# One chunk loop of a gated graph cell: the row-group phase moved ahead of r's products, and two engines' queues reordered to match

**Profile.** One profiled execution on the slowest core, in us unless ns is written; L12 is line 12 of the kernel. 1 busy time (PEld: TensorE's weight loads), 2 busy tenths in 40 slices (PEclk: granted clock), 3 DMA queues, 4 the chain that ended last, 5 costly groups with the idle time before them and its releaser, 6 DMA issues.

```text
span 451.9 us, 10671 instructions
## 1 busy us (share of the span) xinstructions
PE 439.5 (97%) x3200; PEld 412.4 (91%) x3200; DVE 375.9 (83%) x644; ACT 207.8 (46%) x424; POOL 259.8 (57%) x266
## 2 busy tenths in 40 slices
PE   7899999999999999999999999999999999999992
PEld 6699999999999999999999999999999999999992
DVE  6878898888889888889888888988888988888873
ACT  2355445445435445544544544544454454455441
POOL 5777777565566555756556655655655665564000
PEclk9999999999999999999999999999999999999997
DMA  5545556655645555555555554555655465555105
GB/s 110 78 77 88 86 89 89 99 89 85 91 71 87 88 92 83 92 81 74 90 90 90 89 88 76 82 87 93 89 84 85 71 94 87 90 88 84 24 14 73
DMA packets 218289, 37.49 MB, mean 83 GB/s; under 512 B 213538, under 2 KB 215204, under 8 KB 218276
## 3 DMA queue, kind: packets, MB, share of 16 engines
q1 hardware_dynamic: 205744, 23.10, 38.0%
q0 software_dynamic: 8192, 13.15, 14.5%
q10 hardware_dynamic: 4340, 1.09, 1.1%
HBM read 27.85 MB, written 13.11 MB: 91 GB/s over the span
## 4 chain that ended last, share of the span: by engine, by line
PE 95%; DVE 1%; DMA 1%; issue 1%; POOL 0%; ACT 0%; POOLq 0%; DVEq 0%
PE ps_z L660 23%; PE ps_r L660 23%; PE ps_in L660 18%; PE ps_uh L645 14%; PE ps_hn L660 8%; PE ps_r L667 5%; PE ps_in L667 2%; PE ps_z L667 1%; DMA h_nat<-in_L_rec_emb_dram,idx_all 1%; DMA items_sb<-in_r_items_dram 1%; PE ps_in L625 0%; POOL h_nat L298 0%; DVE idx_all L425 0%; PE ps_uh L608 0%; DVE oT L494 0%
## 5 line engine op out<-in xcount | busy, mean ns | idle before, releaser
L298 POOL DMA_INDIRECT h_nat<-in_L_rec_emb_dram,idx_all x256 | 257.2, 1005 | 153.4 <-PE ps_uh L645 82.4
L373 ACT ACTIVATE r_sb<-ps_r 128x400 f32<-128x400 f32 x64 | 32.3, 505 | 192.4 <-PE ps_r L667 192.4
L645 PE MATMUL ps_uh<-AT,h_nat 64*128 64x150 f32 x1024 | 83.8, 289 | 1.3 <-DMA h_nat<-in_L_rec_emb_dram,idx_all 1.3
L557 DVE SCALAR_TENSOR_TENSOR t_sb<-ps_hn,bhn_sb,r_sb 128x400 f32<-128x400 f32 x64 | 39.4, 615 | 44.4 <-ACT r_sb L373 44.4
L645 PEld LDWEIGHTS ps_uh<-AT,h_nat 64*128 64x128 f32 x1024 | 74.9, 186 | 1.5 <-DMA h_nat<-in_L_rec_emb_dram,idx_all 1.5
L533 DVE TENSOR_TENSOR u_lo<-ps_uh,u_hi 128x800 fp32r<-128x800 f32 x64 | 62.8, 981 | 0.1
L352 ACT ACTIVATE u_hi<-ps_uh 128x800 fp32r<-128x800 f32 x64 | 55.1, 861 | 0.0
L660 PE MATMUL ps_in<-u_hi,C_hi 128*128 128x400 f32 x128 | 51.0, 398 | 0.0
L382 ACT ACTIVATE n_sb<-p_sb 128x400 f32<-128x400 f32 x64 | 34.5, 539 | 31.2 <-DVE p_sb L564 31.2
L524 DVE TENSOR_TENSOR hT_lo<-hT,hT_hi 128x400 fp32r<-128x400 f32 x64 | 36.8, 575 | 12.6 <-ACT hT L343 10.9
L667 PE MATMUL ps_z<-rs_bd,v_rows 64*128 64x200 f32 x128 | 45.5, 355 | 0.0
(11 more groups left out here) (100 smaller groups left out, 989.4 us busy)
## 6 DMA issues: line engine op xcount, KB each, us to landing
out_dram<-oT SPq DMA_DIRECT2D x126, 100.0 KB
A_sq<-in_r_A_dram SPq DMA_DIRECT2D x252, 39.1 KB
h_nat<-in_L_rec_emb_dram,idx_all POOLq DMA_INDIRECT x256, 3.3
w_ih_sb<-in_L_rec_w_ih_dram ACTq DMA_DIRECT2D x1, 384.0 KB, 3.6
out_dram<-oT ACTq DMA_DIRECT2D x2, 100.0 KB
w_hh_sb<-in_L_rec_w_hh_dram ACTq DMA_DIRECT2D x1, 192.0 KB, 4.0
A_sq<-in_r_A_dram ACTq DMA_DIRECT2D x4, 39.1 KB
items_sb<-in_r_items_dram SPq DMA_DIRECT2D x1, 100.0 KB, 2.4
```

The costliest lines, as they stand in the source:

```text
L298: pool.indirect_dma_start(out=h_nat[j][:, t, :], out_offset=None, in_=emb, in_offset=bass.IndirectOffsetOnAxis(ap=idx_all[:, at:at + 1], a ...
L373: act.activation(r_sb[par][:, :], ps_r[:, 0:CT], ACT.Sigmoid).then_inc(r_made, 1)
L557: dve.scalar_tensor_tensor(out=t_sb[par][:, :], in0=ps_hn[:, 0:CT], scalar=bhn_sb[:, 0:1], in1=r_sb[par][:, :], op0=ALU.add, op1=ALU.mult) ...
L645: last = pe.matmul(uh[:, g % 2], h_nat[j][rows, g, :], AT[j // 2][rows, :, at:at + 2, 0:PART], start=True, stop=True)
```

**Timings so far.**

| quantity | value |
|---|---|
| median of 3 runs | 453.74 us |
| profiled execution, its own time | 453.73 us |
| its span | 451.9 us |
| TensorE, matmuls busy | 439.5 us (97%) |
| VectorE busy | 375.9 us (83%) |
| ScalarE busy | 207.8 us (46%) |
| GpSimd busy | 259.8 us (57%) |
| chain that ended last, by engine | PE 95%, DVE 1%, DMA 1%, issue 1% |
| ScalarE: r's sigmoid, split_u, n's tanh, mean of one | 505, 861, 539 ns |
| VectorE: t, low part of h, low part of u, mean of one | 615, 575, 981 ns |

**Computes.**

```python
hidden = emb[items]                                        # (512, 50, 128)
input_in = A[:, :, :n] @ (hidden @ w_in.T + b_in) + b_iah
input_out = A[:, :, n:] @ (hidden @ w_out.T + b_out) + b_oah
gi = concatenate([input_in, input_out], 2) @ w_ih.T + b_ih
gh = hidden @ w_hh.T + b_hh
i_r, i_i, i_n = split(gi, 3, 2); h_r, h_i, h_n = split(gh, 3, 2)
resetgate = sigmoid(i_r + h_r)                             # r
inputgate = sigmoid(i_i + h_i)                             # z
newgate = tanh(i_n + resetgate * h_n)                      # n
return newgate + inputgate * (hidden - newgate)
```

**Change tried.** On TensorE the phase on two row groups comes behind hn's products and in front of r's; r's products then end r's sum. The waits move along: the phase now waits for r_made, z_made and p_made of the chunk before right behind hn. On ScalarE the next chunk's `split_h`, `copy_h` and `split_u` stand in front of r's sigmoid, and on VectorE `split_h` and `split_u` in front of t.

```diff
 # ScalarE
+                if not (number(c) and c + 1 >= NCH):
+                    split_h(c + 1, 1 - par)
+                    copy_h(c + 1, 1 - par)
+                    split_u(c + 1, 1 - par)
+
                 act.wait_ge(r_done, c + 1)
...
                 act.activation(r_sb[par][:, :], ps_r[:, 0:CT], ACT.Sigmoid).then_inc(r_made, 1)
-                if not (number(c) and c + 1 >= NCH):
-                    split_h(c + 1, 1 - par)
-                    copy_h(c + 1, 1 - par)
-                    split_u(c + 1, 1 - par)
 # VectorE
+                if not (number(c) and c + 1 >= NCH):
+                    split_h(c + 1, 1 - par)
+                    split_u(c + 1, 1 - par)
+
                 dve.wait_ge(r_made, c + 1)
...
-                if not (number(c) and c + 1 >= NCH):
-                    split_h(c + 1, 1 - par)
...
-                if not (number(c) and c + 1 >= NCH):
-                    split_u(c + 1, 1 - par)
 # TensorE
                 gate(ps_hn, 2, of_h).then_inc(hn_done, 1)
 
-                if not (number(c) and c < 1):
-                    pe.wait_ge(r_made, c)
-                pe.wait_ge(u_hi_made, c + 1)
-                gate(ps_r, 0, of_h + of_u, ends=False, low_of=c)
                 if number(c) and c < 1:
                     pe.wait_ge(setup_done, 1)
                 pe.wait_ge(rs_placed, k + 1)
                 if not (number(c) and c < 1):
+                    pe.wait_ge(r_made, c)
                     pe.wait_ge(z_made, c)
                     pe.wait_ge(p_made, c)
-                add_rows(j, ps_r, 0, 0, False, False)
+                add_rows(j, ps_r, 0, 0, True, False)
...
                 pe.wait_ge(r_in_rows_begun, c + 1)
-                add_rows(j, ps_r, 0, 1, False, True).then_inc(r_done, 1)
+                add_rows(j, ps_r, 0, 1, False, False)
                 add_rows(j, ps_in, 2, 1, False, False)
+                pe.wait_ge(u_hi_made, c + 1)
+                gate(ps_r, 0, of_h + of_u, first=False, low_of=c).then_inc(r_done, 1)
                 gate(ps_in, 2, of_u, first=False).then_inc(in_done, 1)
```

**Forecast.** TensorE was taken to bound the kernel, its matmuls busy for 97% of the span. The losses, 32 x 0.3 + 32 x 0.07 + 1.6 = 13.4 us, gave 467 us, range 458 to 478.

**Effect.** The edit cost 7.2% of the run time.

The kernel with the change took 486.51 us (median of 4 runs, 486.23 to 486.80), beside 453.78 us for the kernel before: the ratio is 1.072 with a 95% interval of 1.0707 to 1.0733. It is 32.7 us slower, where 13 us were forecast, and lies outside the range that was given (458 to 478 us).

The account below looks back on a forecast made before the run.

Parts of the forecast that it names:

- TensorE bounds the kernel and no matmul is removed, so it can only lose or hide something: Whole kernel: TensorE's matmuls are busy for 97% of the span; the change gains only what it hides, nothing large.
- A stall of some 0.05 us in every chunk: Before the phase: z's sigmoid path takes 0.87 us against 0.83 of cover, if ScalarE is free.
- The phase keeps its length: Phase on row groups: the forecast sum holds no term for a longer phase; no size was given.
- In even chunks the transpose of A and VectorE's queue make it 0.3 us: Even chunks: splits behind the transpose delay t, tanh and z's sigmoid to about 7.0 against 6.66 us, a 0.3 stall.
- 1.6 us once at the start: First phase, freed by v_rows only at 20.67: TensorE idles and does r's nine products later, 9 x 0.18.
- The way to be not slower, a shorter pause behind hn: Before the phase: 0.28 us pause shrinks about 0.1 a chunk, VectorE catches up, near 453 us; 0.06 faster, 0.06 within 0.2%.
- the odd chunks': The sum's term for stalls before the phase in the other 32 chunks: 32 x 0.07 us.

**Why the prediction was wrong: the direction held, the stall was mis-sized, and one term was missing.**

The main cause, outright: the change puts the phase on row groups so close behind z's products that it waits for z's sigmoid in every chunk but the first. hn's last product to the phase takes 0.59 us in the kernel after, against 0.27 us where nothing is waited for, and a phase entered out of that stall takes 1.70 us instead of 1.535. Over 63 chunks the first is 63 x 0.317 = 20.0 us; the second is 62 x 0.168 = 10.4 us; with 1.6 us once at the start that is 32.0 of the 32.7 us lost. Changes of the distance bear it out: with r's three h products (0.55 us) put back in front of the phase the kernel took 470.9 us, 15.6 less; with the same waits moved ahead of hn's products, which makes the distance shorter still, it took 515.3, 28.7 more.

Point by point, as the prediction put it:

- *TensorE bounds the kernel and no matmul is removed, so it can only lose or hide something.* Right: every chunk before takes 6.66 us with TensorE busy, and nothing was won.
- *A stall of some 0.05 us in every chunk.* This is the step that failed. The prediction set 0.87 us (product, sigmoid and 0.05 for the signal) against 0.83 us of cover; that is 0.04, and its sum then took 0.07. Measured: 0.35 for the product, 0.03 until the sigmoid starts, 0.51 for the sigmoid and 0.24 for the signal, together 1.13, against 0.82 of cover. The stall is 0.32 us. The mis-sized term is above all the signal: 0.05 us is what the kernel before and the kernel after both show at one wait at the start, from VectorE's pass to the phase. Of the 0.24, 0.10 hangs on the order of the waits: with the wait for p in front of the wait for z instead of behind it, the gap was 0.14 us and the kernel took 479.3 us, 7.2 less. A like gap of 0.15 us stood in front of hn's first full-array product when all the waits were moved there. The gap is no constant, though: in the run with r's h products in front, which took the wait for r out of this row, it was 0.10 us with the wait for p still behind. What sets its size is not shown. The Trainium skill, "Perfetto Trace Analysis", section "Identifying Dependency Chains", says that an instruction that waits on several engines may have extra wait instructions put in front of it. That fits a gap that depends on how the waits are lined up, as in the exchange (0.24 against 0.14 us), but no run here shows which instructions were put in.
- *The phase keeps its length.* Not said, but the sum took it so, and 10.4 us were missed there. This is the missing term. In the run with r's h products in front, phases entered without a stall took 1.53 to 1.54 us and those out of a stall 1.64 to 1.74, side by side in one kernel; in the run with the waits ahead of hn all took 1.53 or 1.54, so the new place alone does not lengthen it. The kernel before already had a hint: its one phase that waited (for the setup) took 1.65 us. Why it is so was not tested. The traces show where the time goes: in the kernel after, on average, the aggregation's first weight load starts 0.25 us behind the phase's first matmul (0.11 before), its last matmul 1.28 (1.22), and the last row matmul 1.50 (1.33), and ps_z's second row matmul then comes ahead of ps_r's instead of behind it. Something else has a part in it as well, since the lengths behind a stall step between 1.65 and 1.75 us in a pattern of four chunks, which phases without a stall do not show. The Trainium skill, "TensorE: Matmul & The Clock Gate", part "Packing small matmuls — row/col tiling", says that TensorE pulls weight loads ahead of running matmuls when the row groups do not conflict. If a stall left it less to pull ahead, that would fit the later weight loads, but no run here shows that it is the reason.
- *In even chunks the transpose of A and VectorE's queue make it 0.3 us.* The chain exists, but in the kernel after it sets nothing: counted from the start of the even chunk's phase, tanh ends at 6.24 us on average and z's last product at 6.37. The longer chunk had given VectorE the room that the prediction said it would lack. That 0.3 is close to the measured stall is luck, as another wait makes it. By its own terms the prediction should have had more: 10.1 - 6.66 is 3.4 and not 3.3, and the terms then add up to 7.2 and not 7.0, a stall of 0.6 and a time of some 476 us. The chain comes out when the first wait shrinks: with r's h products in front, z's sigmoid waited for tanh 0.8 us beyond its products in even chunks, the handover was 1.16 against 0.82 us, and the kernel stayed at 470.9, 17 us above the one before. That the transpose is what makes tanh late there is read from VectorE's queue, where t and p stand behind it; a kernel without it was not run.
- *1.6 us once at the start.* Right: the first phase starts at 20.61 (before: 20.67) and r's nine products, 9 x 0.18, follow it instead of lying in the wait.
- *The way to be not slower, a shorter pause behind hn.* It does not exist: the pause without a wait is 0.27 to 0.28 us behind hn as behind r. The Trainium skill, "TensorEngine Tiling (Array Packing)", section "Key Properties", states that a change of tiling mode drains TensorE. The trace shows some 0.09 us more than the usual 0.18 from product to product, the same in both places. It does not show a full drain: in the kernel before, r's last product is recorded to 207.20 and the phase starts at 207.13, with the ends of matmuls modelled in the profile.

Side by side: of the 13.4 us forecast, 9.6 were the even chunks', 2.2 the odd chunks' and 1.6 the start's; measured were 20.0 for the handover of all chunks, 10.4 for the longer phase and 1.6 for the start. The forecast split of even and odd chunks was the wrong shape, since all chunks pay the same handover. Some 0.7 us of the loss are not assigned.

The halves of the change tell nothing simpler. TensorE's part alone took 500.6 us, because z's sigmoid then also waits for a late tanh. The new queues alone took 493.6 us, because t, now behind the splits, holds up hn's next products by way of ps_hn. Together they took 486.5: each half is costlier without the other.

**What to carry to other kernels.**

When a phase is moved, list what it overwrites and measure from the last writer through the reader to the phase; if the cover is within a few tenths of a microsecond of that path, the signal's own delay decides. Take it as a range and not from a single wait: here it was 0.05 us at the start and 0.10 to 0.25 us in the loop. Try the wait that ends last behind the ones that are long satisfied; here that gave 7.2 us back. A bound that is hidden today (here VectorE's queue) can set how much a mend of the first one gives back. An experiment that moves an operation out of a wait must not end in a new wait of its own: with ps_z's row matmuls and their wait put behind the aggregation, the stall in front of the phase was gone, 0.37 us were lost inside it, and the kernel still took 481.7 us.

**What the runs showed of the hardware that was not expected.**

- From the end of a pass to the first TensorE instruction that waits for it, when this wait ends last: 0.24 to 0.25 us behind z's sigmoid as the third of four waits in a row, 0.14 us as the last of the four, 0.15 us as the last of five (there with a full-array product behind it), and 0.10 us as the second of three. Behind VectorE's t it was 0.15 us on average as the last of two, and behind VectorE's pass at the start 0.05 us as the first of two. What sets the size is open.
- A phase of 22 matmuls on two row groups: 1.535 us when TensorE runs into it without a stall, 1.64 to 1.83 us when it starts out of one.
- The change from full-array products to row groups costs the same behind r's products and behind hn's, 0.27 to 0.28 us from start to start against 0.18 us between full-array products.
- After a wait of 1.6 to 1.7 us at the start the granted clock fell to 0.50 (1.2 of 2.4 GHz) for some 3.4 us in two of the kernels (the one with ps_z's row matmuls behind the aggregation, and the one with TensorE's part alone), and not in the kernel after, which had waited as long. It cost some 1.5 us, once.
